# Two attentions: the next head's first score tile ahead of the query projection, and query units in the order of their use

### What is the reference?

```python
# layer 1, latent attention (tiles named la)
q = rms_norm(h @ q_a_w, q_a_ln_w) @ q_b_w            # 32 heads of 128 + 64 (rotary)
ckv = h @ kv_a_w                                      # 64 latent + 64 rotary, shared by all heads
kv = rms_norm(c_kv, kv_a_ln_w) @ kv_b_w
scores = (q_pass . k_pass + rope(q_rot) . rope(k_rot)) * 192 ** -0.5
x = x + softmax(causal(scores)) @ v @ o_w
# layer 2, grouped attention (tiles named ga): 32 query heads, 8 key heads of 64
q, k = rope(h @ wq, h @ wk); v = h @ wv
x2 = x2 + softmax(causal(q . k / 8)) @ v @ wo
# then top 4 of 16 experts for every token
a = silu(h @ w1) * (h @ w3); moe = sum(gate * (a @ w2))
```

### What was edited?

In every slot TensorE issues the first score tile of head k+1 (`scores(k + 1, 0)`) ahead of the projection of a query unit, not behind it, and VectorE masks that tile ahead of the rotation of the unit. The units are made in the order 3, 0, 2, 1 of the query tiles. Where a head's queries are new (k a multiple of 4), each group of score tiles waits for the units that it reads; before, the first group waited for all four.

```diff
+TILE_OF_UNIT = [3, 0, 2, 1]
...
@@ TensorE, project @@
-    last = nc.tensor.matmul(bank[:, 0:4 * a.width], q_src[:, slot, P * (u % 4):P * (u % 4) + P],
+    last = nc.tensor.matmul(bank[:, 0:4 * a.width], q_src[:, slot, P * TILE_OF_UNIT[u % 4]:P * TILE_OF_UNIT[u % 4] + P],
...
@@ TensorE, scores @@
+                if k % 4 == 0:
+                    pe.wait_ge(q_lo_done, heads + (k + (1, 3, 4)[n] + 1))
                 if n == 0 and k % 4 == 0:
-                    pe.wait_ge(q_lo_done, heads + (k + 4 + 1))
...
@@ TensorE, slot @@
                 if s.turns:
                     turn_probs(k - 2, 2, heads, heads2)
+                if s.ahead:
+                    scores(k + 1, 0, heads, heads4, rounds16, loads)
                 if s.unit is not None:
                     project(s.unit, unit, nxt, loads if s.unit == 0 else None)
-                if s.ahead:
-                    scores(k + 1, 0, heads, heads4, rounds16, loads)
...
@@ ScalarE, queries_hi; VectorE, rotate and queries_lo: u % 4 becomes TILE_OF_UNIT[u % 4] @@
...
@@ VectorE, slot @@
                 if s.turned_unit is not None:
                     queries_lo(s.turned_unit, unit)
+                if s.ahead:
+                    mask_and_max(k + 1, 0, heads3)
                 if s.unit is not None:
                     rotate(s.unit, unit)
-                if s.ahead:
-                    mask_and_max(k + 1, 0, heads3)
```

More of the change, by code:

```diff
@@ L846, in queries_hi @@
                 h = 4 * (u % UQ // 4)
-                nc.scalar.activation(qt_hi[:, h:h + 4, P * (u % 4):P * (u % 4) + P],
+                nc.scalar.activation(qt_hi[:, h:h + 4, P * TILE_OF_UNIT[u % 4]:P * TILE_OF_UNIT[u % 4] + P],
                                      unit_banks(u, unit)[1][:].rearrange("p (h n) -> p h n", h=4), ACT.Copy).then_inc(q_hi_done, 1)
@@ L930, in rotate @@
                 x = unit_banks(u, unit)[0][:, 0:4 * a.width].rearrange("p (h n) -> p h n", h=4)[:, :, a.width - DR:a.width]
-                j = u % 4
+                j = TILE_OF_UNIT[u % 4]
                 nc.vector.tensor_tensor(rot_a[u % 2][:], x, rope[:, 0, j:j + 1, :].to_broadcast([P, 4, DR]), ALU.mult)
@@ L941, in queries_lo @@
                 h = 4 * (u % UQ // 4)
-                cols = slice(P * (u % 4), P * (u % 4) + P)
+                cols = slice(P * TILE_OF_UNIT[u % 4], P * TILE_OF_UNIT[u % 4] + P)
                 nc.vector.tensor_tensor(qt_lo[:, h:h + 4, cols], unit_banks(u, unit)[1][:].rearrange("p (h n) -> p h n", h=4),
```

### What did one profiled run look like?

The page is one execution under the profiler, slowest core; times in us unless marked ns, Lnnn a source line. Parts: engine busy times, 40 slices in busy tenths (PEclk is TensorE's granted clock), DMA queues, the critical chain, the costliest instruction groups (busy, mean ns, idle before and its releaser), DMA issues. The chain is left out here.

```text
span 2309.4 us, 48420 instructions
## 1 busy us (share of the span) xinstructions
PE 2037.1 (88%) x13270; PEld 1628.5 (71%) x13271; DVE 1488.1 (64%) x4550; ACT 1248.9 (54%) x3670; POOL 1040.8 (45%) x1566
## 2 busy tenths in 40 slices
PE   6779999999999999956699999999999996289992
PEld 5657887887888788745577777777777776267771
DVE  3856666666666666647667777777777766833335
ACT  3446666666666566634266666666666664133330
POOL 0233444444444344336455555555555552066661
PEclk9789999999999999987799999999999997599996
DMA  9320000000000000045500000010010015132225
GB/s 260 92 84 1 0 15 10 0 0 23 2 0 14 11 0 0 14 146 180 192 15 18 32 16 18 16 36 14 17 36 16 18 35 191 41 97 88 88 87 205
DMA packets 78547, 122.82 MB, mean 53 GB/s; under 512 B 12770, under 2 KB 57571, under 8 KB 77475
## 3 DMA queue, kind: packets, MB, share of 16 engines
q1 hardware_dynamic: 70914, 101.55, 14.0%
q0 software_dynamic: 7584, 20.72, 2.9%
HBM read 83.05 MB, written 39.19 MB: 53 GB/s over the span
## 5 line engine op out<-in xcount | busy, mean ns | idle before, releaser
L661 POOL TENSOR_SCALAR la_probs<-la_probs,la_inverse 128x512 f32<-128x512 f32 (+3 forms) x512 | 262.8, 532 | 418.2 <-DVE la_inverse L961 418.2
L661 POOL TENSOR_SCALAR ga_probs<-ga_probs,ga_inverse 128x512 f32<-128x512 f32 (+3 forms) x512 | 263.1, 533 | 273.9 <-DVE ga_inverse L961 271.7
L953 DVE CUSTOM_DVE_ANT_0 la_probs<-la_ps_s,mask 128x512 f32<-128x512 f32 (+3 forms) x512 | 240.6, 489 | 210.4 <-PE la_ps_s L725 199.5
L953 DVE CUSTOM_DVE_ANT_0 ga_probs<-ga_ps_s,mask 128x512 f32<-128x512 f32 (+3 forms) x512 | 236.2, 485 | 166.1 <-PE ga_ps_s L725 165.0
L856 ACT ACTIVATE ga_probs<-ga_probs,ga_neg_max 128x512 f32<-128x512 f32 (+3 forms) x512 | 284.8, 556 | 60.9 <-DVE ga_neg_max L953 60.8
L856 ACT ACTIVATE la_probs<-la_probs,la_neg_max 128x512 f32<-128x512 f32 (+3 forms) x512 | 286.1, 559 | 28.9 <-DVE la_neg_max L953 28.8
L725 PE MATMUL la_ps_s<-la_keys,la_qt_hi 128*128 128x512 f32 (+3 forms) x1024 | 261.1, 343 | 9.8 <-DMA la_keys<-scratch_lk 4.8
L725 PE MATMUL ga_ps_s<-ga_keys,ga_qt_hi 128*128 128x512 f32 (+3 forms) x512 | 181.6, 367 | 35.2 <-DVE ga_qt_lo L943 19.0
L740 PE MATMUL ga_ps_t<-ident,ga_probs 128*128 128x128 f32 x1280 | 206.7, 276 | 1.5 <-POOL ga_probs L661 0.5
L648 POOL TENSOR_TENSOR ga_q_tok<-ga_rot_a,ga_rot_b 128x512 f32<-128x512 f32 x128 | 163.9, 1280 | 89.6 <-DVE ga_rot_b L936 88.0
L740 PE MATMUL la_ps_t<-ident,la_probs 128*128 128x128 f32 x1280 | 202.8, 273 | 1.6 <-POOL la_probs L661 0.7
(11 more groups left out here) (306 smaller groups left out, 5259.9 us busy)
## 6 DMA issues: line engine op xcount, KB each, us to landing
ga_keys<-scratch_fk SPq DMA_DIRECT2D x34, 256.0 KB, 2.6
scratch_fk<-w SPq DMA_DIRECT2D x8, 1024.0 KB, 4.8
w_lo<-in_L_ffn_w SPq DMA_DIRECT2D x8, 1024.0 KB, 10.8
w_lo<-scratch_expert_rows SPq DMA_DIRECT2D x3, 2048.0 KB, 12.7
ga_q_src<-scratch_fq SPq DMA_DIRECT2D x5, 1024.0 KB, 4.9
ga_values<-scratch_fv SPq DMA_DIRECT2D x34, 128.0 KB, 2.0
lw_raw_o<-in_L_attn_o_w SPq DMA_DIRECT2D x8, 512.0 KB, 9.1
x_res<-in_L_attn_hidden_states SPq DMA_DIRECT2D x2, 2048.0 KB, 20.3
```

The source lines that it names most:

```text
L661: last = nc.gpsimd.tensor_scalar(pr, pr, inverse[k % P_RING][:, c:c + 1], 1.0, ALU.mult, ALU.mult)
L953: nc.vector.tensor_tensor_reduce(out=probs[k % P_RING][:, P_OFF[q]:P_OFF[q] + nk], in0=ps_s[(3 * k + n) % 2][:, col:col + nk], in1=mask[:, ...
```

### How fast was the old version?

| | before |
|---|---|
| time, median of 3 runs | 2318.57 us (2310.7 to 2319.82) |
| the profiled execution's own time | 2311.17 us |
| its span | 2309.4 us |
| mean granted TensorE clock | 0.943 of full speed |
| busy, of the span | TensorE 88%, VectorE 64%, ScalarE 54%, GpSimd 45% |
| latent attention, 400 to 600 us | TensorE busy 197.65 of 200 us, VectorE 134.75, granted clock 1.00 |
| grouped attention, 1600 to 1800 us | TensorE busy 189.62 of 200 us, VectorE 143.98, granted clock 1.00 |

### What was predicted before the run?

The prediction took TensorE to bound both attentions, so only its waits count. Its terms, -19 + 19 - 8 + 3 = -5, say -7 us with small ScalarE gains, gave 2311 us, range 2288 to 2328 us.

### What happened to the run time?

The edit hardly moved the run time (-0.43%).

| | before | after |
|---|---|---|
| first measurement, median | 2318.57 us (5 runs, 2310.7 to 2322.89) | 2308.12 us (5 runs, 2306.52 to 2308.95) |
| ratio, 95% interval | | 0.9957 [0.9937, 0.9978] |
| measured again beside the kernel before | 2318.05 us (23 runs, 2308.31 to 2322.93) | 2317.53 us (12 runs, 2307.65 to 2321.85) |
| ratio, 95% interval | | 1.0002 [0.9987, 1.0017] |
| span of the two profiled executions | 2309.4 and 2321.2 us | 2304.7 and 2313.3 us |

The two attentions are all that the change touches. Together they are 3.4 us shorter in the first pair of traces and 0.9 us in the second. The rest of the first measurement's 10 us was not found in them. One kernel's runs lie up to 16 us apart, and the two intervals do not overlap.

The account below looks back on a forecast made before the run.

Parts of the forecast that it names:

- The new wait in slots 4 and 8 of the grouped attention: Grouped attention: mask ahead of rotation ends GpSimd's add some 0.6 us later, TensorE waits; +19 us over 31 slots.
- The wait for new queries in slots 3 and 7 of the grouped attention: Grouped attention: first score tile's 19.0 us of waits go, as tile 3's unit is made three slots earlier; about -19 us.
- The latent slots 3 and 7: Latent attention: score matmul starts 0.50 us behind the last projection matmul, 0.23 when pipelined; 0.27 in each of 31, -8 us.
- The batch boundaries: Latent attention, three times at a new batch: tile waits for keys from DRAM with the projection now behind it; +3 us.
- The latent slots 4 and 8: Latent attention: add half as wide, projection longer, so the chain should still end before TensorE arrives; no term in the sum.
- strongest way to a slower time: Latent slots 4 and 8: later rotation delays ScalarE's copy of the unpositioned half and the exponentials; 0.6 us longer, about 2330 us.
- Small gains in ScalarE's earlier start: ScalarE starts earlier on the exponentials; small gains that take the sum from -5 to say -7 us.

### Why the forecast time was right, and where its terms were not

The forecast was 2311 us, 7 us less than before. The change measured 2308.12 us in a first set of runs (ratio 0.9957) and 2317.53 us in a second (ratio 1.0002). Both lie in the forecast range of 2288 to 2328 us. The mechanism of the largest terms was right; that the sum came out so near is in part luck. Its five terms of the attentions, -19, +19, -8, +3 and nothing, measured -19.1, +16.0, -10.3, +6.5 and +3.6, and the misses, up to 3.6 us each, have both signs: forecast -5, measured -3.4.

**Main cause of the outcome.** Two gains and three losses nearly cancel. They are read from the distances between the groups of values matmuls (L758), which TensorE starts in every second slot. Making the query units in the order of their use, with a wait only for the units read, is worth 29 us: alone it took 2290.32 us, ratio 0.9877. Moving the next head's first score tile ahead of the projection, and its mask ahead of the rotation, takes most or all of it back: without the unit order it took 2397.7 us, ratio 1.0351, and on top of the unit order it costs 18 to 27 us, so that both together come to 0 to 10 us of gain. In two pairs of traces the two attentions are 3.4 us and 0.9 us shorter than before, of some 1579 us; with the unit order alone they were 26.7 us shorter. The figures below are of the first pair unless the second is named.

**The new wait in slots 4 and 8 of the grouped attention, right.** The forecast said that a mask of 0.6 us put ahead of the rotation would delay GpSimd's add and with it the transpose of the next query unit, for +19 us, the vanished mask wait already counted. TensorE's wait for that add came out at 36.7 us, from 2.4, and the slots cost +16.0 us (0.57 us across slot 4 and 0.49 across slot 8, where the forecast had 0.6). With VectorE's old order put back in these slots alone the kernel took 2300.41 us, the wait was 3.1 us, the transposes were 4.38 us apart instead of 4.98, and the grouped attention was 15.6 us shorter, as short as with the unit order alone (728.6 and 728.9 us). So in the grouped attention VectorE's order makes the whole loss, and TensorE's order makes none. The 16.2 us of waits for the mask that the change removed were no gain: they were back (15.6 us) in the fastest kernel of all, since both waits end on the same busy VectorE. Each engine has its own instruction stream and meets the others only through semaphores, as the Trainium skill has it in "Trainium Architecture — The Big Picture", section "Inside one NeuronCore". This trace agrees: one 0.6 us instruction put ahead on VectorE moved the start of a TensorE instruction, two engines further on by way of GpSimd, by 0.6 us.

**The wait for new queries in slots 3 and 7 of the grouped attention, right.** The forecast was that the first score tile no longer waits, as the unit that it reads is made three slots earlier: -19 us. Measured -19.1, and -17.8 in the second pair. The values matmuls behind it do now wait for ScalarE's copy, 15.3 us instead of 4.8.

**The latent slots 3 and 7, right in kind.** Forecast -8 us, from a gap of 0.27 us ahead of the first score matmul in each of 31 slots; measured -10.3, or 0.37 to 0.38 us in each of 27 that are not at a batch boundary. The size was low because only that gap was counted. With the unit order alone, and TensorE's old order in the slot, the score matmul starts 0.23 us behind the projection instead of 0.50, and the first two matmuls of the tile take 0.46 us instead of 0.57: 0.27 and 0.11 us. So this gain, too, comes from the unit order and not from the new order in the slot.

**The batch boundaries, mis-sized.** Forecast +3 us for the three of them, since the projection of 1.2 us stands behind the wait for keys from DRAM instead of filling it; measured +6.5, and +7.9 in the second pair. The waits grew from 1.54, 1.57 and 1.69 us to 2.89, 2.83 and 2.68. At the first and the third boundary the chip then lowered TensorE's clock, which it had not done before, and their distances grew by 2.67 and 2.56 us, that of the second by 1.25. At 1.25 each the projection explains some 3.7 us of the 6.5, and the lowered clock the rest. The first boundary in the profile of the kernel before and then, in the second fence, after:

```profile
347.00:349.00 2.00, 0.46 (x3) 0.33 (x3) 0.84 (x3) 0.71 (x3) 1.09 (x2) 1.00 0.41 168
349.00:351.00 2.00, 2.00 (x11) 0.79 (x11) 0.70 (x2) 0.00 (x0) 0.00 (x0) 1.00 0.00 0
```

```profile
344.00:347.00 3.00, 0.11 (x2) 0.09 (x1) 0.86 (x2) 1.79 (x6) 1.46 (x4) 0.90 0.50 175
347.00:349.00 2.00, 2.00 (x5) 1.61 (x6) 0.26 (x1) 0.00 (x0) 0.00 (x0) 0.50 0.00 0
```

The third figure from the end is the granted clock, 1.00 and 1.00 before, 0.90 and 0.50 after. With the projection put back ahead of the scores, and the rotation ahead of the mask, in slot 7 of the latent attention only, the three distances were 16.4 to 16.5 us instead of 17.6 to 19.1.

**The latent slots 4 and 8, missed.** The forecast had no change there, as the add is half as wide. Measured +3.6 us, on average 0.06 us across slot 4 and 0.18 across slot 8. It comes from the new order in the slot: with the unit order alone most distances across slot 8 are 11.66 us, as before, and with the new order alone 11.84, as with both. One slot 4 of the traces shows the way. The rotation behind the mask delays ScalarE's copy of the unpositioned half by 0.69 us; in the kernel before, ScalarE was idle 0.50 us ahead of the exponentials that follow, and this gap takes up most of the delay. ScalarE's copy of the probabilities is left 0.07 us late, and TensorE's transposes behind it 0.08 us. This is the chain that the prediction named as its strongest way to a slower time, at 0.6 us a slot and 2330 us in all; it exists, at a tenth to a third of that size. Whether VectorE's order alone makes it was not run.

**"Small gains in ScalarE's earlier start", wrong.** The forecast took 2 us off its sum of -5 for these. Nothing of the kind appears: the distances between the values matmuls add up to -3.4 us without them. ScalarE's exponentials do wait less for the masks, 20.5 us instead of 60.9 in the grouped attention and 3.8 instead of 28.9 in the latent one, but TensorE, which bounds both, gains nothing by it that the distances show.

**What was measured beyond this.** Some 7 us of the first set's 10 lie outside the attentions, and the second set did not show them. Each attention of a kernel agreed within 1.5 us from trace to trace, while two traces of the kernel before, unchanged, reached the first values matmul at 161.4 and 171.0 us, with a granted clock of 0.91 and 0.72 in the stretch from 40 to 70 us. Whether the first five runs of the changed kernel all had the shorter start is not shown, since only one of them was traced. Their mean granted clocks are on record and point that way: 0.940 to 0.941 in these five, against 0.935 to 0.939 in eleven of the twelve of the second set (2312.1 to 2320.1 us of span), and 0.941 in the twelfth, which took 2307.65 us like the first five.

### What carries over to other kernels?

A wait that vanishes from the list is no gain by itself: follow the engine that released it to what it does next, and price the slot from start to start of the same instruction. Where two consumers share one engine, here the mask for the scores and the rotation for the next unit, look at the one with the longer chain behind it first: here that is the rotation, with GpSimd's add and TensorE's transpose behind it, and the order that puts it first made the grouped attention 15.6 us shorter. When a change joins two edits, time each alone; here one held the whole gain and the other took most or all of it back.

### What did the runs show of the hardware that was not expected?

After an idle stretch of TensorE of 2.7 to 3.0 us at a batch boundary, the clock was lowered in 10 of 12 cases over four traces; after 1.5 to 1.7 us, in 2 of 12 over four others. The cost was 1.3 to 1.7 us each time: sixteen values matmuls took 4.07 us instead of 2.38 in one of the two rare cases. In the four traces with the long stretches TensorE's projection also stood behind the idle stretch and not ahead of it, so the length of the stretch as the cause is not separated from that. The rare case in the kernel with the unit order alone reads:

```profile
566.25 4.07 PE L761 MATMUL la_ps_v<-la_probs_t,la_values 128*64 128x512 f32 x16
```

```profile
567.00:569.00 2.00, 2.00 (x8) 0.73 (x6) 0.22 (x2) 0.00 (x0) 0.00 (x0) 0.50 0.00 0
569.00:571.00 2.00, 2.00 (x15) 1.39 (x12) 0.00 (x0) 0.53 (x2) 0.00 (x0) 0.79 0.00 0
571.00:573.00 2.00, 2.00 (x20) 1.96 (x19) 1.43 (x7) 1.91 (x7) 0.35 (x1) 1.00 0.00 0
```

The third figure from the end is the granted clock: it is at 0.50 and comes back to 1.00 while TensorE stays busy throughout. The Trainium skill, "TensorE: Matmul & The Clock Gate", section "Part 1: The HAM clock gate", tells of two states, 1.2 and 2.4 GHz. These rows agree: 0.50 and 1.00 are the two levels, and 0.79 is a stretch with both. Whether the clock falls is not fixed by the program: the same kernel was lowered at two of three boundaries in one execution and at all three in another.

The preparation of the weights, 40 to 100 us into the span, ran at quite different clocks from one execution to the next of one kernel (0.91 and 0.74 against 0.72 and 0.60), and the first values matmul came up to 9.6 us later with the lower clock. That is more than the whole change moved in the attentions.
